# The skip term D x of a Mamba2 layer: from TensorE's diagonal matmuls to a multiply on VectorE and an add on GpSimd

## The chip, the cores and the metric

The kernel runs on all 8 cores of one Trainium2 chip. Its time is the device time of the slowest core in microseconds; the runs of the kernel before have a median of 465.25 us (464.61 to 465.63, 3 runs).

## What is computed

Two transformer-like layers over 2048 tokens of width 256. The first is a Mamba2 mixer (8 heads of 64, state 64) beside a linear mixing of the same normalised input; the second is grouped attention beside a mixture of experts. The change is in the mixer's inner term:

```python
y = _chunked_ssd(x, dt, A, Bm, Cm)
y = y + x * D[None, None, :, None]
y = y.reshape(b, l, D_INNER)
y = y * jax.nn.silu(z)
y = y * jax.lax.rsqrt(jnp.mean(y * y, axis=-1, keepdims=True) + EPS) * norm_w
return y @ W_out.T
```

Here x is the convolved and activated input (512 channels), D one number for each head of 64 channels, and z the gate.

## The kernel before, in words

Every core computes the whole first layer, since the scan runs over all tokens; the second layer is divided among the cores. The first part, `mixer_phase`, takes the tokens in 16 chunks of 128 (index c), four chunks to a block of 512 (index b; j is the chunk's place in its block). Each engine has its own program, written out by hand, and the engines meet at semaphores. The main loop of each runs over c; places 1 to 3 in an iteration are where TensorE's loop inserts the projections of later blocks and other side work (`slots`), which go through two PSUM banks in turn.

In iteration c, TensorE runs `chunk_back(c)`: the state's part of the output (L1276, bank B_YO), the skip term (L1280), the head matmuls (L1285, both into bank B_YD), and the state's update (L1289). Then come the transposes of the chunk before's gated output (L1295, into B_YO, so they wait for `yoff_in`: VectorE must have read the bank at L959), side work, `chunk_front(c + 1)` (L1262, L1263, and the transposes of x, L1266, into bank B_XTR), exponents' inputs (L1252, L1254), the output projection of the chunk before (L1303), and the transposes of a normalised row (L1210, which waits for VectorE's L990).

VectorE in iteration c: `y_sum(c)` (L959 multiplies B_YO by the decay into yv, L963 adds B_YD, and counts up `own_in`), `next_state(c)` (L968), `chunk_rows(c + 1)` (L939 and L940 read B_CB; L944 multiplies B_XTR by dt into xdt, and counts up `xdt_ready`), `chunk_weights(c + 1)` (L951, the product of the decay matrices with cb), `second_norm(c - 2)` (L990), the convolution taps of the next block (L863; six for j = 0, six behind three short operations L929 to L932 for j = 1, three for j = 2), and `row_done(c - 1)` (L976 to L984).

GpSimd in iteration c: `gate(c)` (L550, yv times the activated z, waits for `own_in`), two short steps each for the scale of the output (L554, L556) and of the second norm (L561, L563; `rstd2_ready`, for which L990 waits), then `weigh(c + 1)` (L537, xdt times the decay, and L540, the state times the decay). ScalarE activates, exponentiates and copies out of PSUM.

The skip term is four matmuls for each chunk: x, laid out with channels on partitions, is the stationary operand, and a diagonal block of D the moving one. The matrix `skip_diag` is built once, on GpSimd, at the start:

```python
nc.gpsimd.tensor_tensor(skip_diag[:], ident[:].unsqueeze(1).broadcast_to([P, KI, P]), d_skip[:].unsqueeze(2).broadcast_to([P, KI, P]),
                        ALU.mult).then_inc(diag_set, 1)
```

Of the kernel before, what the change touches and what calls it, by code (L numbers as in the profile page):

```python
# [16 lines left out]
ALU = mybir.AluOpType  # L17
# [298 lines left out]
def mixer_phase(nc, a, s):  # L316

    ctx = ExitStack()
    with ctx:
# [38 lines left out]
        def half_of(parts, q):  # L358
# [21 lines left out]
        scan = sb("scan", [P, 2 * NH * P + 4 * DI])  # L380
        skip_diag = sb("skip_diag", [P, KI, P])
        factors = scan[:].rearrange("p (r n) -> p r n", r=RANK)
        lmat = scan[:, 0:2 * NH * P].rearrange("p (a n) -> p a n", a=2)
        xdt, xw = (scan[:, (4 + i) * DI:(5 + i) * DI] for i in range(2))
        yv = sb("yv", [P, 2, DI])
# [26 lines left out]

        xn_hi, ring_act, xc_ready, dt_exp, l_ready, diag_set, ss_ready, yT_ready, v_out, rope_hi = (sem(n) for n in (
            "xn_hi", "ring_act", "xc_ready", "dt_exp", "l_ready", "diag_set", "ss_ready", "yT_ready", "v_out", "rope_hi"))

        ring_dve, xn_ready, conv_step, conv_done, halo_done, dt_step, dt_abs, dA_ready, cb_ready, xdt_ready, m_ready, yoff_in, own_in, \
            state_ready, x_done, ln_step, xn2_ready = (sem(n) for n in (
                "ring_dve", "xn_ready", "conv_step", "conv_done", "halo_done", "dt_step", "dt_abs", "dA_ready", "cb_ready", "xdt_ready", "m_ready",
                "yoff_in", "own_in", "state_ready", "x_done", "ln_step", "xn2_ready"))

# [53 lines left out]
        def _(pool):  # L474
# [16 lines left out]
            def first_scale(tiles, stats_done, steps_before):  # L491
# [19 lines left out]
            first_scale(slice(0, CH), 2, 0)  # L511
            pool.wait_ge(small_in, 16)
            nc.gpsimd.tensor_tensor(skip_diag[:], ident[:].unsqueeze(1).broadcast_to([P, KI, P]), d_skip[:].unsqueeze(2).broadcast_to([P, KI, P]),
                                    ALU.mult).then_inc(diag_set, 1)
            pool.wait_ge(xn_ready, CH)
# [109 lines left out]
        def _(act):  # L625
# [61 lines left out]
            def conv_silu(b, k):  # L687
# [129 lines left out]
        def _(dve):  # L817
# [116 lines left out]
            def chunk_rows(n):  # L934
# [225 lines left out]
        def _(pe):  # L1160
# [96 lines left out]
            def chunk_front(n):  # L1257
# [11 lines left out]
            def chunk_back(c):  # L1269
# [48 lines left out]
            def maxima_ahead(chunks):  # L1318

                for u in chunks:  # L1320
                    if u == 0:
                        pe.wait_ge(ring_act, taken_by_act("qa", 0, 0))
                        pe.wait_ge(ring_dve, taken_by_dve("kd", 0, 1))
                        pe.wait_ge(own_set, 1)
                        pe.wait_ge(xdt_ready, NC)
                    elif u == 1:
                        pe.wait_ge(own_in, NC)
                    elif u == 2:
                        pe.wait_ge(yT_ready, NC)
                    else:  # L1330
                        pe.wait_ge(s.max_out, chunks_left(u))
# [717 lines left out]
def layout(inputs):  # L2049
# [5 lines left out]
    def rows(w, k):  # L2055
# [68 lines left out]
```

## Time and profile before

| what | value |
| --- | --- |
| median of the runs | 465.25 us (464.61 to 465.63) |
| the profiled execution's own time | 468.05 us |
| its span on the slowest core (core 0) | 466.3 us |
| spans of the other cores | 461.3 to 463.1 us |
| TensorE busy | 434.8 us (93%) |
| VectorE busy | 309.1 us (66%) |
| ScalarE busy | 223.6 us (48%) |
| GpSimd busy | 195.2 us (42%) |

The profile is of one execution, and the views are of core 0 unless a row says otherwise. PE is TensorE, DVE VectorE, ACT ScalarE, POOL GpSimd. Busy time is time in which an engine works on an instruction; idle time ahead of an instruction is put down to what released it. The mixer's main loop runs from about 53 us to 304 us, the second layer after it.

### The profile page before, as it was taken

How to read it: one execution, taken by the hardware profiler on the slowest of the kernel's cores; microseconds unless marked ns; L12 is line 12 of the kernel's file. 1: busy time of each engine (PE TensorE's matmuls, PEld its weight loads, DVE VectorE, ACT ScalarE, POOL GpSimd, SP SyncE). 2: the span in 40 equal slices, each digit the busy share in tenths (PEclk: the TensorE clock that was granted, in tenths of full speed). 3: DMA queues.
4: the chain of work that ended last, by engine and by line, in shares of the span. 5: the costliest groups of instructions: out<-in, count | busy, mean ns of one | idle time of the engine just before them, and what ended most of it. 6: DMA issues, size and time to landing. Idle time of an engine off the chain costs nothing. (4 is left out here: it accounts for less than half of the span.)

```text
span 466.3 us, 8694 instructions; the slowest of 8 cores (461.3 to 466.3 us)
## 1 busy us (share of the span) xinstructions
PE 434.8 (93%) x3100; PEld 320.3 (69%) x3100; DVE 309.1 (66%) x658; ACT 223.6 (48%) x472; POOL 195.2 (42%) x239
## 2 busy tenths in 40 slices
PE   5899989989999999998889989988999999999996
PEld 2665766667777777776667668866677777676774
DVE  3596577966686886769455664479766666666532
ACT  2246434328453366352293323446555555555652
POOL 6230332942245426434446563343244444444420
PEclk9689999979999999999899999999999999999998
DMA  7910000000000000000000000032111221213000
GB/s 204 324 42 14 0 1 1 2 1 1 1 0 0 2 2 0 1 0 2 0 1 1 1 0 2 0 123 71 35 40 65 69 78 61 75 64 99 4 2 25
DMA packets 7788, 16.52 MB, mean 35 GB/s; under 512 B 1217, under 2 KB 4162, under 8 KB 7618
## 3 DMA queue, kind: packets, MB, share of 16 engines
q1 hardware_dynamic: 7600, 15.93, 10.9%
q8 instruction: 26, 0.43, 0.4%
q14 instruction: 16, 0.13, 0.1%
q10 hardware_dynamic: 146, 0.03, 0.0%
HBM read 15.70 MB, written 0.26 MB: 34 GB/s over the span
## 5 line engine op out<-in xcount | busy, mean ns | idle before, releaser
L209 DVE TENSOR_REDUCE part_max<-psum 128x1 f32<-128x512 f32 (+1 forms) x80 | 49.0, 631 | 28.5 <-PE psum L196 20.9
L1822 ACT ACTIVATE probs<-psum 128x512 f32<-128x512 f32 (+1 forms) x80 | 44.2, 553 | 47.5 <-PE psum L1688 27.0
L550 POOL TENSOR_TENSOR zs<-yv,zs 128x512 f32<-128x512 f32 x16 | 20.7, 1291 | 101.3 <-DVE yv L963 99.0
L1604 POOL TENSOR_TENSOR ex_lo<-ex_raw,ex_hi 128x768 fp32r<-128x768 f32 x22 | 40.7, 1849 | 45.9 <-ACT ex_hi L1794 45.9
L863 DVE SCALAR_TENSOR_TENSOR conv<-pre,small,conv 128x512 f32<-128x512 f32 x60 | 51.0, 905 | 0.3
L537 POOL TENSOR_TENSOR scan<-scan,decay 128x512 f32<-128x512 f32 x16 | 28.1, 1754 | 36.5 <-DVE scan L944 36.5
L103 PE MATMUL psum<-stage 128*128 128x512 f32 (+1 forms) x80 | 36.0, 450 | 4.1 <-DVE stage L845 3.8
L719 ACT ACTIVATE yT<-psum 128x512 f32<-128x512 f32 x16 | 9.5, 596 | 57.4 <-PE psum L1295 57.4
L1702 PE MATMUL psum<-probs,values 128*32 128x128 f32 (+3 forms) x768 | 35.0, 256 | 0.0
L105 PE MATMUL psum<-stage 128*128 128x512 f32 (+1 forms) x80 | 33.0, 412 | 0.0
L104 PE MATMUL psum<-stage 128*128 128x512 f32 (+1 forms) x80 | 32.9, 412 | 0.0
L1621 POOL TENSOR_TENSOR h_lo<-gated,h_hi 128x256 fp32r<-128x256 f32 x22 | 16.1, 734 | 38.3 <-ACT h_hi L1870 38.3
L714 ACT ACTIVATE scan<-psum 128x512 f32<-128x512 f32 x32 | 19.1, 598 | 27.1 <-PE psum L1254 27.0
L1303 PE MATMUL psum<-wo,yT 128*128 128x256 f32 x128 | 30.5, 381 | 0.0
L1285 PE MATMUL psum<-scan 128*128 128x64 f32 x256 | 30.3, 272 | 0.0
L1285 PEld LDWEIGHTS psum<-scan 128*128 128x128 f32 x256 | 29.9, 192 | 0.0
L103 PE MATMUL psum<-xo_hi,ex_hi 128*128 128x256 f32 x88 | 29.1, 331 | 0.2 <-DVE qT L1969 0.2
L1702 PEld LDWEIGHTS psum<-probs,values 128*32 128x32 f32 x768 | 16.2, 108 | 15.9 <-issue 12.8
L1303 PEld LDWEIGHTS psum<-wo,yT 128*128 128x128 f32 x128 | 23.7, 190 | 3.1
L1987 DVE SCALAR_TENSOR_TENSOR xn<-psum,comb,xn 128x256 f32<-128x256 f32 x44 | 19.1, 476 | 9.7 <-PE psum L105 9.7
L104 PE MATMUL psum<-xo_lo,ex_hi 128*128 128x256 f32 x88 | 24.8, 282 | 0.0
L105 PE MATMUL psum<-xo_hi,ex_lo 128*128 128x256 f32 x88 | 24.7, 281 | 0.0
(284 smaller groups left out, 1160.6 us busy)
## 6 DMA issues: line engine op xcount, KB each, us to landing
ex_raw<-in_experts SPq DMA_DIRECT2D x22, 384.0 KB, 3.0
scan<-in_factors SPq DMA_DIRECT2D x1, 2048.0 KB, 16.0
x<-in_u SPq DMA_DIRECT2D x3, 512.0 KB, 17.1
xc<-in_w_xbc SPq DMA_DIRECT2D x1, 640.0 KB, 9.5
zs<-in_w_zdt SPq DMA_DIRECT2D x1, 520.0 KB, 7.3
x<-in_u SPq DMA_DIRECT2D x2, 256.0 KB, 3.1
wo<-in_w_out SPq DMA_DIRECT2D x1, 512.0 KB, 17.1
k_parts<-in_w_own SPq DMA_DIRECT2D x1, 274.0 KB, 6.4
```

Of the source, the lines that this page charges most:

```text
L103: nc.tensor.matmul(out, w_hi, m_hi, start=first, stop=False)
L104: nc.tensor.matmul(out, w_hi, m_lo, start=False, stop=False)
L105: return nc.tensor.matmul(out, w_lo, m_hi, start=False, stop=last)
L209: nc.vector.tensor_reduce(s.part_max[:, p % 2, sp % SPH, first // BANK:first // BANK + 1], s.psum[:, MAX_BANKS[u], 0:w], AX, ALU.max).then ...
L537: nc.gpsimd.tensor_tensor(heads_of(xw), heads_of(xdt), decay[:, b % 2, 1, heads_at(n)].unsqueeze(2).broadcast_to([P, NH, HD]), ALU.mult).t ...
L550: nc.gpsimd.tensor_tensor(zs[:, b % 2, j, :], yv[:, c % 2, :], zs[:, b % 2, j, :], ALU.mult).then_inc(y_ready, 1)
L863: nc.vector.scalar_tensor_tensor(conv[:, n, :], pre[:, n, w:w + BLK], conv_w[:, n, w:w + 1], conv[:, n, :], ALU.mult, ALU.add).then_inc(co ...
L1285: i = nc.tensor.matmul(psum[:, B_YD, here], lmat[:, c % 2, h * P:(h + 1) * P], xdt[:, here], start=False, stop=h == NH - 1)
L1303: i = nc.tensor.matmul(psum[:, B_CB, 0:D], yT[:, c % 2, k, :], wo[:, k, :], start=k == 0, stop=k == KI - 1)
L1604: nc.gpsimd.tensor_tensor(w_lo[:, e % WRING, :], w_raw[:, e % RAWS, :], w_hi[:, e % WRING, :].bitcast(F32), ALU.subtract).then_inc(w_lo_re ...
L1702: i = nc.tensor.matmul(psum[head * OW:(head + 1) * OW, B_PV, P - w // GQ:P], vst[:, g, j, :], pr[:, :, head, :], start=j == 0, stop=j == ( ...
L1822: nc.scalar.activation(probs[:, n % PRING, 0:w], psum[:, B_S + n % 2, 0:w], ACT.Exp, scale=float(DH) ** -0.5).then_inc(prob_ready, 1)
```

## The change

The skip matmuls, `skip_diag` and its semaphore go. VectorE, in `chunk_rows`, multiplies the same PSUM bank of x transposed once more, by D in place of dt, into one of two new buffers xd. GpSimd, in `gate`, adds xd to yv in place, waits for that, and gates as before. D is now laid out once for each head instead of once for each channel. The head matmuls start their PSUM region themselves. The bank of x transposed, TensorE's next transposes and the first scores of the second layer wait for `xd_ready` instead of `xdt_ready`. ScalarE, which overwrites xc for a later block, waits for the transposes of x instead of the head matmuls.

```diff
-SMALL = (NH, NH, KI, XT * TAPS, XT, KI, NH + 4)
+SMALL = (NH, NH, NH, XT * TAPS, XT, KI, NH + 4)
...
-        skip_diag = sb("skip_diag", [P, KI, P])
-        xdt, xw = (scan[:, (4 + i) * DI:(5 + i) * DI] for i in range(2))
+        xdt, xw, *xd = (scan[:, (4 + i) * DI:(5 + i) * DI] for i in range(4))
...
-            pool.wait_ge(small_in, 16)
-            nc.gpsimd.tensor_tensor(skip_diag[:], ident[:].unsqueeze(1).broadcast_to([P, KI, P]), d_skip[:].unsqueeze(2).broadcast_to([P, KI, P]),
-                                    ALU.mult).then_inc(diag_set, 1)
...
             def gate(c):
                 b, j = c // CH, c % CH
                 pool.wait_ge(own_in, c + 1)
+                pool.wait_ge(xd_ready, c + 1)
+                nc.gpsimd.tensor_tensor(yv[:, c % 2, :], yv[:, c % 2, :], xd[c % 2], ALU.add).then_inc(y_step, 1)
+                pool.wait_ge(y_step, c + 1)
...
-                    wait(act, ydiag_mm, CH * (b - 1))
+                    wait(act, xtr_mm, CH * (b - 1))
...
                 nc.vector.tensor_tensor(heads_of(xdt), heads_of(psum[:, B_XTR, :]), dt[:, n // CH % 2, heads_at(n)].unsqueeze(2).broadcast_to([P, NH, HD]),
                                         ALU.mult).then_inc(xdt_ready, 1)
+                wait(dve, y_step, n - 1)
+                nc.vector.tensor_tensor(heads_of(xd[n % 2]), heads_of(psum[:, B_XTR, :]), d_skip.unsqueeze(2).broadcast_to([P, NH, HD]),
+                                        ALU.mult).then_inc(xd_ready, 1)
...
-                wait(pe, xdt_ready, n)
+                wait(pe, xd_ready, n)
                 for k in range(KI):
                     i = nc.tensor.transpose(psum[:, B_XTR, k * P:(k + 1) * P], xc[:, b % 2, k, tok], ident[:])
...
-                pe.wait_ge(diag_set, 1)
                 wait(pe, own_in, c)
-                for k in range(KI):
-                    nc.tensor.matmul(psum[:, B_YD, k * P:(k + 1) * P], xc[:, b % 2, k, tok], skip_diag[:, k, :], start=k == 0, stop=False)
                 pe.wait_ge(m_ready, c + 1)
                 pe.wait_ge(xdt_ready, c + 1)
                 for h in range(NH):
                     here = slice(h * HD, (h + 1) * HD)
-                    i = nc.tensor.matmul(psum[:, B_YD, here], lmat[:, c % 2, h * P:(h + 1) * P], xdt[:, here], start=False, stop=h == NH - 1)
+                    i = nc.tensor.matmul(psum[:, B_YD, here], lmat[:, c % 2, h * P:(h + 1) * P], xdt[:, here], start=True, stop=True)
...
-                        pe.wait_ge(xdt_ready, NC)
+                        pe.wait_ge(xd_ready, NC)
```

VectorE's instructions from the sum of chunk 5 to the first taps behind it, before (`scan` is the buffer of lmat, xdt, xw and xd):

```order
L963 TENSOR_TENSOR yv<-psum,yv 128x512
L968 TENSOR_TENSOR state<-psum,state_d 64x512
L939 COPY btok<-psum 128x64
L940 TENSOR_TENSOR cb<-psum,upto 128x128
L944 TENSOR_TENSOR scan<-psum,dt 128x512
L951 TENSOR_TENSOR scan<-scan,cb 128x1024
L990 TENSOR_SCALAR xn<-x,mv,rstd 128x256
L929 SCALAR_TENSOR_TENSOR cum_part<-cum_high,small,cum_part 128x128
```

And the same piece now:

```order
L965 TENSOR_TENSOR yv<-psum,yv 128x512
L970 TENSOR_TENSOR state<-psum,state_d 64x512
L938 COPY btok<-psum 128x64
L939 TENSOR_TENSOR cb<-psum,upto 128x128
L943 TENSOR_TENSOR scan<-psum,dt 128x512
L946 TENSOR_TENSOR scan<-psum,small 128x512
L953 TENSOR_TENSOR scan<-scan,cb 128x1024
L992 TENSOR_SCALAR xn<-x,mv,rstd 128x256
L928 SCALAR_TENSOR_TENSOR cum_part<-cum_high,small,cum_part 128x128
```

The multiply by D (L946) stands between the one by dt and the product with cb.

GpSimd's instructions of one iteration, before:

```order
L550 TENSOR_TENSOR zs<-yv,zs 128x512
L554 TENSOR_TENSOR yvar<-ss,eps 128x1
L556 TENSOR_TENSOR yr<-yvar,neg_half 128x1
L561 TENSOR_TENSOR var<-mv,eps 128x1
L563 TENSOR_TENSOR rstd<-var,neg_half 128x1
L537 TENSOR_TENSOR scan<-scan,decay 128x512
L540 TENSOR_TENSOR state_d<-state,decay 64x512
```

And now:

```order
L543 TENSOR_TENSOR yv<-yv,scan 128x512
L549 TENSOR_TENSOR zs<-yv,zs 128x512
L553 TENSOR_TENSOR yvar<-ss,eps 128x1
L555 TENSOR_TENSOR yr<-yvar,neg_half 128x1
L560 TENSOR_TENSOR var<-mv,eps 128x1
L562 TENSOR_TENSOR rstd<-var,neg_half 128x1
L533 TENSOR_TENSOR scan<-scan,decay 128x512
L536 TENSOR_TENSOR state_d<-state,decay 64x512
```

The add (L543) is the first of the iteration, and all six others stand behind it.

TensorE's instructions around the head matmuls, before:

```order
L1276 MATMUL psum<-state,cT 128x512
L1280 MATMUL psum<-skip_diag,xc 128x128 x4
L1285 MATMUL psum<-scan 128x64 x8
L1289 MATMUL psum<-scan,btok 64x512
L1295 MATMUL psum<-ident,zs 128x128 x4
```

And now:

```order
L1278 MATMUL psum<-state,cT 128x512
L1284 MATMUL psum<-scan 128x64 x8
L1288 MATMUL psum<-scan,btok 64x512
L1294 MATMUL psum<-ident,zs 128x128 x4
L103 MATMUL psum<-stage 128x512
```

The four skip matmuls are gone and nothing else on TensorE has moved.

## Rows read from the trace of the kernel before

**Rows 1.** The page: span, and the engines' busy time, share, instructions.

```profile
span 466.3 us, 8694 instructions; the slowest of 8 cores (461.3 to 466.3 us)
...
PE 434.8 (93%) x3100; PEld 320.3 (69%) x3100; DVE 309.1 (66%) x658; ACT 223.6 (48%) x472; POOL 195.2 (42%) x239
```

**Rows 2.** Groups by line, VectorE: busy us, mean ns | idle us before, releaser.

```profile
L944 DVE TENSOR_TENSOR scan<-psum,dt 128x512 f32<-128x512 f32 x16 | 11.1, 691 | 0.7 <-PE psum L1266 0.7
L963 DVE TENSOR_TENSOR yv<-psum,yv 128x512 f32<-128x512 f32 x16 | 11.1, 691 | 18.1 <-PE psum L1285 17.3 <-DVE yv L959 0.5
```

**Rows 3.** TensorE's waits, whole span: us in total, times, longest.

```profile
PE psum L1295 <- DVE yv L959: 7.3, 4, 3.2
...
PE psum L1210 <- issue: 2.2, 2, 1.3
...
PE psum L1262 <- ACT xc L698: 1.9, 2, 1.1
...
PE psum L1229 <- ACT xn2T L639: 0.9, 1, 0.9
```

**Rows 4.** Groups by line, GpSimd, columns as in rows 2.

```profile
L550 POOL TENSOR_TENSOR zs<-yv,zs 128x512 f32<-128x512 f32 x16 | 20.7, 1291 | 101.3 <-DVE yv L963 99.0 <-issue 2.4
```

**Rows 5.** Windows, cores 0 and 2: length, busy time of engines, clock third from end.

```profile
core 0: us, PE busy (x) PEld busy (x) DVE busy (x) ACT busy (x) POOL busy (x), PEclk, DMA share, GB/s
87.70:108.00 20.30, 17.59 (x84) 13.26 (x84) 16.29 (x25) 4.86 (x11) 10.41 (x12) 0.83 0.00 0
...
234.30:246.70 12.40, 10.65 (x63) 7.54 (x63) 6.74 (x13) 11.56 (x23) 7.15 (x11) 1.00 0.01 2
...
84.90:102.50 17.60, 14.90 (x84) 11.21 (x84) 15.72 (x23) 4.86 (x11) 10.41 (x12) 1.00 0.00 0
...
228.40:242.40 14.00, 12.26 (x64) 8.83 (x62) 6.68 (x12) 11.55 (x22) 8.18 (x13) 0.88 0.01 2
```

**Rows 6.** Timeline of TensorE, chunk 3: start us, us, instruction.

```profile
108.90 1.05 PE L1280 MATMUL psum<-skip_diag,xc 128*128 128x128 f32 x8
109.79 1.90 PE L1285 MATMUL psum<-scan 128*128 128x64 f32 x16
111.62 1.07 PE L1289 MATMUL psum<-scan,btok 128*64 128x512 f32 x2
```

**Rows 7.** Timeline of VectorE, chunk 5 to 6; idle time before in brackets.

```profile
146.24 0.23 DVE L939 COPY btok<-psum 128x64 f32<-128x64 f32 x1 [2.61 <-PE psum L1263]
...
147.19 1.22 DVE L951 TENSOR_TENSOR scan<-scan,cb 128x1024 f32<-128x1024 f32 x1
148.32 1.13 DVE L990 TENSOR_SCALAR xn<-x,mv,rstd 128x256 f32<-128x256 f32 x1
149.38 1.13 DVE L929 SCALAR_TENSOR_TENSOR cum_part<-cum_high,small,cum_part 128x128 f32<-128x128 f32 x1
```

**Rows 8.** Two lines of VectorE: durations ns min/median/max, first and last start.

```profile
L863 DVE SCALAR_TENSOR_TENSOR conv<-pre,small,conv x60: 722/744/1826, 25.6 to 219.8; 128x512 f32<-128x512 f32 x60
...
L990 DVE TENSOR_SCALAR xn<-x,mv,rstd x16: 399/1126/1136, 102.0 to 302.3; 128x256 f32<-128x256 f32 x16
```

**Rows 9.** Timeline of GpSimd, chunk 5 to 6.

```profile
147.35 1.95 POOL L537 TENSOR_TENSOR scan<-scan,decay 128x512 f32<-128x512 f32 x1 [1.80 <-DVE scan L944]
149.27 1.08 POOL L540 TENSOR_TENSOR state_d<-state,decay 64x512 f32<-64x512 f32 x1
```

**Rows 10.** Timeline of all engines, chunk 14 to 15.

```profile
275.70 1.52 POOL L563 TENSOR_TENSOR rstd<-var,neg_half 128x1 f32<-128x1 f32 x1
277.19 1.04 POOL L537 TENSOR_TENSOR scan<-scan,decay 128x512 f32<-128x512 f32 x1
277.34 1.05 DVE L990 TENSOR_SCALAR xn<-x,mv,rstd 128x256 f32<-128x256 f32 x1 [0.51 <-POOL rstd L563]
...
278.48 0.30 PE L1210 MATMUL psum<-ident,xn 128*128 128x128 f32 x1 [1.29 <-issue]
```

**Rows 11.** Timeline of all engines, chunk 6 to 7.

```profile
162.17 0.55 POOL L563 TENSOR_TENSOR rstd<-var,neg_half 128x1 f32<-128x1 f32 x1
162.22 1.22 DVE L951 TENSOR_TENSOR scan<-scan,cb 128x1024 f32<-128x1024 f32 x1
```

More of the change, by code:

```diff
@@ L411, in mixer_phase @@
             "ring_mm", "seg_mm", "xtr_mm", "cb_mm", "ydiag_mm", "yoff_mm", "state_mm", "ytr_mm", "out_mm"))
-        xn_hi, ring_act, xc_ready, dt_exp, l_ready, diag_set, ss_ready, yT_ready, v_out, rope_hi = (sem(n) for n in (
-            "xn_hi", "ring_act", "xc_ready", "dt_exp", "l_ready", "diag_set", "ss_ready", "yT_ready", "v_out", "rope_hi"))
-        ring_dve, xn_ready, conv_step, conv_done, halo_done, dt_step, dt_abs, dA_ready, cb_ready, xdt_ready, m_ready, yoff_in, own_in, \
+        xn_hi, ring_act, xc_ready, dt_exp, l_ready, ss_ready, yT_ready, v_out, rope_hi = (sem(n) for n in (
+            "xn_hi", "ring_act", "xc_ready", "dt_exp", "l_ready", "ss_ready", "yT_ready", "v_out", "rope_hi"))
+        ring_dve, xn_ready, conv_step, conv_done, halo_done, dt_step, dt_abs, dA_ready, cb_ready, xdt_ready, m_ready, yoff_in, own_in, xd_ready, y_step, \
             state_ready, x_done, ln_step, xn2_ready = (sem(n) for n in (
                 "ring_dve", "xn_ready", "conv_step", "conv_done", "halo_done", "dt_step", "dt_abs", "dA_ready", "cb_ready", "xdt_ready", "m_ready",
-                "yoff_in", "own_in", "state_ready", "x_done", "ln_step", "xn2_ready"))
+                "yoff_in", "own_in", "xd_ready", "y_step", "state_ready", "x_done", "ln_step", "xn2_ready"))
         seg_ready, xw_ready, state_dec, zs_ready, y_ready, pow_step, yr_ready, rstd2_ready, rope_step, rope_done = (sem(n) for n in (
@@ L2066, in layout @@
         "small": np.ascontiguousarray(np.concatenate(
-            [*(np.broadcast_to(f("L0_attn_" + n), (P, NH)) for n in ("dt_bias", "A_log")), np.repeat(f("L0_attn_D"), HD).reshape(KI, P).T,
+            [*(np.broadcast_to(f("L0_attn_" + n), (P, NH)) for n in ("dt_bias", "A_log", "D")),
              f("L0_attn_conv_w").reshape(XT, P, TAPS).transpose(1, 0, 2).reshape(P, XT * TAPS), f("L0_attn_conv_b").reshape(XT, P).T,
```

## The prediction

> **What bounds the kernel now.** I read the page first: the cores lie between 461.3 and 466.3 us, core 0 is the slowest, and on it TensorE is busy for 93% of the span, VectorE for 66%, GpSimd for 42% [rows 1]. A count by share would say that TensorE sets the time and that its work should go elsewhere. That is an average, so I went through the 16 chunks of the mixer one by one, with three questions: what TensorE waits for, what VectorE waits for, and where the clock falls.
>
> VectorE's sum L963 waits for TensorE's head matmuls 17.3 us in all [rows 2]; this happens in 12 chunks, by 0.5 to 1.9 us. There TensorE is the later of the two, and binds. In the other four, chunks 1, 2, 6 and 10, it is TensorE that waits: its transposes L1295 wait for VectorE's L959, 7.3 us in four waits (0.9, 2.7, 0.5 and 3.2) [rows 3]. Two shorter kinds of waits matter too: L1210 twice (it needs VectorE's L990), and L1262 and L1229 for ScalarE, of which 1.9 - 1.1 = 0.82 and 0.93 us lie behind chunk 11 [rows 3]. GpSimd waits 101.3 us ahead of its gate [rows 4], so it has room on the whole, but not everywhere, as the last chunks show.
>
> The clock: from the start of chunk 2 to that of chunk 3, core 0 took 20.30 us at a granted clock of 0.83, core 2 took 17.60 us at 1.00, for the same work. From chunk 11 to 12 core 0 took 12.40 us at 1.00 and core 2 14.00 us at 0.88 [rows 5]. Ahead of these stretches TensorE had waited 2.7 us in one piece, and 0.82 and 0.93 us in two. So a stretch at the lower level (1.2 GHz in place of 2.4) costs 14.00 - 12.40 = 1.6 us in the one place and 20.30 - 17.60 = 2.7 in the other. A wait of TensorE can cost twice, and does on one core and not on another.
>
> **The change, part by part.**
>
> *Skip matmuls.* The first of a chunk's skip matmuls starts at 108.90, the first head matmul at 109.79 [rows 6]: 0.89 us. Sixteen chunks make 14.2 us, if TensorE binds in all.
>
> *The multiply on VectorE.* L944 is the same operation on the same bank with another factor: 0.691 us [rows 2]. It stands ahead of L951, L990 and the convolution taps, and TensorE's L1295 of the next chunk waits for what follows them (L959).
>
> *The add on GpSimd.* The gate L550, which reads and writes the same amount, takes 1.291 us [rows 4]. The add starts when own_in comes, and while it runs VectorE does L968 and waits for TensorE (2.61 us at L939 in chunk 5 [rows 7]). It costs nothing itself. It moves all that GpSimd has queued behind: with the step to the semaphore 1.37 us for the gate, the powers L556 and L563, L537 and L540. The gate's result is wanted only a chunk later.
>
> *Who holds whom.* L863 takes 0.744 us in the median and up to 1.826, L990 0.399 and up to 1.136 [rows 8]: the long ones start while a GpSimd operation of some size is in progress, and end about 0.2 us less than their own length after it. In chunk 5, L537 starts 0.16 us after L951 and takes 1.95 us, where it takes 1.04 with nothing in its way [rows 7, 9, 10]. So whichever of the two starts first holds the other off. L951 itself was held in none of the 16 chunks: 1.22 us here as in chunk 6 [rows 7, 11]. But it always started ahead of L537; now the new multiply stands between xdt_ready and L951, and an idle GpSimd will start L537 first. I take the price from the taps: L951 is held. The Trainium skill, page SBUF — State Buffer, section "Who interferes with whom", states the same as a lock: a VectorE instruction with two SBUF inputs and a GpSimd instruction that reads SBUF exclude each other, the first to issue holding it to its end. The trace agrees for the large operations and not for the powers on one column: in chunk 6 L951 started 0.05 us after L563 and still took 1.22 us [rows 11]. By the page's rule chunks 6 and 12 to 14 would each lose some 0.4 us more, by the row nothing; I take the row.
>
> *Chunk 5 to 6, walked.* The products of xdt end at 147.27. L537 starts at 147.35 as before and ends at 148.39 (1.04). The multiply runs until 147.9 beside it; L951 is held and ends at 149.4 (148.4 before). L540 follows, to 150.35; L990 behind it ends at 150.55 and L929 at 150.9, where it ended at 150.51 [rows 7, 9]. So VectorE loses 0.3 us, not 0.69: the multiply lies beside an operation of GpSimd that used to hold L990.
>
> *The same walk for the others.* Chunk 0 to 1: L951 ends 1.0 later and no hold is saved behind it: +1.0. Chunk 1 to 2: L537 was already late, +0.7. Chunks 5 and 9: +0.3 each. In chunks 2 to 4, 7 and 8 VectorE is 0 to 0.7 later and TensorE 0.89 earlier; between L959 and L1295 lie VectorE's wait at L963, 0.7 to 1.2 us there, and the 1.07 us of L1289 [rows 6]: some 1.6 to 2.1 to spare, so TensorE still binds.
>
> *Chunks 6 and 12 to 14.* Here VectorE reaches L951 early, and GpSimd, 1.37 us later, is still at its powers. In chunk 14, L563 took 1.52 us behind L951, L990 waited 0.51 us for it and ran 1.05 us beside L537, and TensorE waited 1.29 us for L990 [rows 10]. With the shift L556 too falls behind L951: L990 ends 1.35 us later in chunk 14, 0.35 in 13 (where it was late by other work), and TensorE's L1210 by 0.5 in 12 and 0.45 in 6 after what it had to spare.
>
> *Chunk 11* saves nothing: L1262 of chunk 12 waits for xc at the end of a chain on ScalarE that begins ahead of the skip matmuls, so 0.82 us of wait becomes 1.7.
>
> *The rest.* skip_diag's single operation on GpSimd lies in a wait for a weight copy; ScalarE's earlier release of xc waits for a chunk long done; the table of four more columns is one small transfer. Nothing each.
>
> **The sum**, against the profiled execution, 468.05 us:
> - chunks 0, 3, 4, 5, 8, 9, 12: 7 x 0.89 = 6.2 saved, 0.2 of it lost at L1210 in chunk 2;
> - chunks 1, 2, 6, 10: 1.0 + 0.7 + 0.3 + 0.3 = 2.3 lost;
> - chunks 7, 13, 14, 15: 3.56 saved less 0.45 + 0.5 + 0.35 + 1.35 = 0.9 saved;
> - chunk 11: 0.
>
> That is 4.6 us saved at an unchanged clock. But each wait of TensorE for VectorE grows by 0.89 and by what VectorE lost: 0.9 to 2.8 in chunk 1, 2.7 to 4.3 in 2, 0.5 to 1.7 in 6, 3.2 to 4.4 in 10; 1.75 to 2.6 after chunk 11, and 1.3 to 2.6 in 14. The cost of that is bounded from below by nothing, and above by 9.2 us: a long stretch (2.7) in chunk 1 and a short one (1.6) in each of 6, 10, 11 and 14, with core 0 already paying chunk 2. I take 4.3: a wait like chunk 2's old one cost core 0 and spared core 2 [rows 5], and the time is the slowest core's, so 1.6 for chunk 1; half of that, 0.8, for 6, 11 and 14 each; 0.3 for 10. Net 0.3 saved: 467.75 for an execution like the profiled one. That one stands 2.8 above the median of the runs, 465.25, so I predict **464.9 us**. A measurement of this kernel can tell about 0.2%, 0.93 us, from no change.
>
> **Rivals.**
> - *The clock holds.* The new waits of 1.7 to 2.8 us fall so that the granted clock stays up. For it: core 2 passed chunk 2's 2.7 us at 1.00 [rows 5]. Against: neither core 0 nor core 2 passed both chunk 2 and chunk 11. 465.25 - 4.6 = 460.6.
> - *The clock falls behind every grown wait*: one mechanism, in chunks 1, 6, 10, 11 and 14. It decides if even the shortest of them, chunk 6's 1.7 us, is followed by a stretch at the lower level. For it: on core 2 such a stretch followed the waits behind chunk 11, 1.75 us together, and the slowest of eight cores counts. Against: on core 0 none followed the same waits [rows 5]. 465.25 - 4.6 + 9.2 = 469.9, slower.
> - *TensorE binds throughout*, VectorE and GpSimd have room by their shares: 465.25 - 14.2 = 451.0. Against it stand the four waits of L1295 [rows 3].
> - That the matmuls stay, or that they move elsewhere, is excluded by the order of the instructions.
>
> **How the numbers follow.** Forecast 0.43, its own range 463.0 to 466.8 (1.9 us either way, for the half clock stretches that I counted at half). Clock holds 0.27, clock falls everywhere 0.23, TensorE throughout 0.07. The range 460 to 469 leaves out the last, and the outer part of the falling clock: under 0.2. Faster: 0.27 + 0.07 + 0.11 of the forecast's own; same 0.22; slower 0.23 less the little that ends near no change, and 0.10 of the forecast's: 0.33.
>
> **What would show it.** TensorE busy falls by 17 us in the lines view (the skip group gone) while the idle time ahead of its transposes of y rises from 7.3 to about 13 us. In chunk 5 to 6 GpSimd's product with the decay starts ahead of VectorE's product with cb, takes 1.04 us, and the latter 1.7 to 1.8. The add takes 1.3 us. Chunks 4, 5 and 9 begin 0.9 us sooner after their predecessors; the stretch from chunk 1 to 2 shows a clock below one on several cores. I am wrong if L951's successor keeps 1.22 us everywhere, if the wait of chunk 6 stays under a microsecond, or if the granted clock of the cores rises.

## The result, and the profile after

The changed kernel takes 472.58 us (median of four executions, 471.12 to 472.97), the kernel before 464.93 beside it (463.5 to 465.63): a ratio of 1.0163, interval 1.013 to 1.0196. It is slower by 7.65 us; 464.9 was forecast, and 469 was the end of the range. Later runs fell on other chips, on some of which pairs of cores ran at a lower clock for most of the span whatever the kernel; such executions are left out below, and where a kernel has no others, the spans of its remaining cores are given. Stage lengths at a full clock agree between the chips to 0.1 us, whole times do not: the kernel before took 464.8 us on one of them and 467.8 on another.

The page of the changed kernel (its line numbers are shifted by up to four: L1278 is the old L1276, L1284 the old L1285, L1294 the old L1295, L953 the old L951, L533 and L536 the old L537 and L540; L946 is the new multiply, L543 the new add):

```profile
span 470.6 us, 8470 instructions; the slowest of 8 cores (465.3 to 470.6 us)
PE 430.2 (91%) x2972; PEld 311.7 (66%) x2972; DVE 319.0 (68%) x674; ACT 223.9 (48%) x472; POOL 214.1 (45%) x254
```

Against [rows 1] TensorE has 128 matmul records fewer (each of the 64 skip matmuls leaves two), and yet is busy for only 4.6 us less: what remains runs slower. Its waits, core 3 (us in total, times, longest):

```profile
PE psum L1294 <- DVE yv L961: 12.1, 4, 4.4
...
PE psum L1212 <- issue: 5.2, 5, 2.7
PE psum L1264 <- ACT xc L697: 2.8, 2, 1.7
...
PE psum L1182 <- ACT key_pj L679: 2.1, 2, 1.1
```

The waits for VectorE's y product went from 7.3 to 12.1 us, those ahead of the xn2 transposes from 2.2 to 5.2, that for xc from 1.9 to 2.8 [rows 3]. The last line is new to the argument: the first matmul of the mixed rows in chunks 3 and 7 waits for ScalarE, 1.1 us each. In the kernel before, core 0, it was 0.4:

```profile
PE psum L1180 <- ACT key_pj L680: 0.8, 2, 0.4
```

The new instructions cost what was expected (groups by line: busy, mean ns | idle before). The hold of L953 that the prediction walked through is there too. The second block shows it in timelines (start, length) of VectorE and GpSimd on core 5, a line of each in chunk 1 to 2, then chunk 5 to 6:

```profile
L953 DVE TENSOR_TENSOR scan<-scan,cb 128x1024 f32<-128x1024 f32 x16 | 25.6, 1597 | 0.0
...
L946 DVE TENSOR_TENSOR scan<-psum,small 128x512 f32<-128x512 f32 x16 | 10.9, 680 | 0.0
...
L543 POOL TENSOR_TENSOR yv<-yv,scan 128x512 f32<-128x512 f32 x16 | 20.3, 1272 | 99.2 <-DVE yv L965 96.6 <-issue 2.6
```

```profile
79.88 1.21 DVE L953 TENSOR_TENSOR scan<-scan,cb 128x1024 f32<-128x1024 f32 x1
...
79.37 1.64 POOL L495 TENSOR_TENSOR rstd<-rstd,neg_half 128x8 f32<-128x8 f32 x1
...
144.05 0.68 DVE L946 TENSOR_TENSOR scan<-psum,small 128x512 f32<-128x512 f32 x1
144.65 1.75 DVE L953 TENSOR_TENSOR scan<-scan,cb 128x1024 f32<-128x1024 f32 x1
146.31 1.13 DVE L992 TENSOR_SCALAR xn<-x,mv,rstd 128x256 f32<-128x256 f32 x1
147.36 0.34 DVE L928 SCALAR_TENSOR_TENSOR cum_part<-cum_high,small,cum_part 128x128 f32<-128x128 f32 x1
...
144.26 1.05 POOL L533 TENSOR_TENSOR scan<-scan,decay 128x512 f32<-128x512 f32 x1
145.26 2.02 POOL L536 TENSOR_TENSOR state_d<-state,decay 64x512 f32<-64x512 f32 x1
```

In chunk 5 to 6 GpSimd's L533 starts first and takes 1.05, VectorE's L953 is held to 1.75, and L928 takes 0.34 where its counterpart L929 took 1.13 [rows 7]. So far the walk holds. In chunk 1 to 2 a power on eight columns, L495, was in progress when L953 started, and L953 took 1.21.

Where the time went shows in windows from the start of one chunk's L1278 to the next (length, busy time of the engines, third from the end the granted clock; 1.00 is 2.4 GHz, 0.50 is 1.2). Core 3, the slowest; shown are the stages of chunks 2 to 4, 6, 7, 10, 11 and all from chunk 15 on:

```profile
84.90:106.10 21.20, 16.54 (x76) 12.19 (x76) 17.21 (x27) 4.93 (x11) 12.28 (x13) 0.84 0.00 0
106.10:123.40 17.30, 16.23 (x83) 11.74 (x82) 12.21 (x35) 12.01 (x21) 6.98 (x8) 0.90 0.00 1
123.40:137.00 13.60, 13.60 (x74) 9.99 (x73) 10.18 (x19) 6.53 (x17) 6.95 (x8) 1.00 0.01 1
...
151.50:168.30 16.80, 14.74 (x83) 10.83 (x82) 14.30 (x24) 5.41 (x15) 7.28 (x9) 1.00 0.01 2
168.30:185.50 17.20, 16.13 (x84) 11.73 (x82) 12.23 (x36) 11.98 (x22) 9.50 (x14) 0.90 0.00 1
...
213.60:234.20 20.60, 16.19 (x73) 11.97 (x73) 14.30 (x23) 4.46 (x11) 8.34 (x10) 0.83 0.00 1
234.20:249.00 14.80, 12.71 (x57) 8.36 (x55) 8.80 (x14) 11.56 (x23) 9.51 (x14) 0.77 0.00 1
...
281.00:470.60 189.60, 180.88 (x1745) 133.10 (x1743) 114.71 (x268) 98.22 (x210) 73.67 (x78) 0.97 0.16 50
```

The kernel before, core 2, chunks 3 and 4:

```profile
102.50:118.20 15.70, 15.28 (x92) 11.35 (x90) 10.53 (x31) 12.05 (x22) 5.64 (x7) 1.00 0.00 1
118.20:132.70 14.50, 14.50 (x82) 10.89 (x81) 11.19 (x23) 6.54 (x17) 5.67 (x7) 1.00 0.01 1
```

Chunk 4 has its 0.9 us, and chunks 5, 8 and 9 likewise. But the clock is below one in five stages and in the tail (all that follows the start of chunk 15). The other cores show the same with other stages: chunk 1 on five cores (16.8 us, 0.90; 15.2 on the rest), chunk 2 on all, chunk 3 on four, chunk 10 and 11 on all, chunk 14 on seven (13.1 to 13.3 us at 0.74; 10.7 on core 3, where it fell at the start of the tail). In the kernel before, only the stage of chunk 10 was below one on all cores.

So there were two theories. **C**, the clock: the waits that grew let TensorE fall to its lower level, and that is the loss. **V**, the path: VectorE and GpSimd have become the bound, and the clock only follows.

### The profile page after: what moved, and what is told of

It reads as the page before. It is cut to its first block and busy times, and to the rows that moved or that the text cites. A ratio compares the mean times of both kernels' runs of the same rounds, so it can differ in the third digit from the quotient of the medians.

```text
span 470.6 us, 8470 instructions; the slowest of 8 cores (465.3 to 470.6 us)
## 1 busy us (share of the span) xinstructions
PE 430.2 (91%) x2972; PEld 311.7 (66%) x2972; DVE 319.0 (68%) x674; ACT 223.9 (48%) x472; POOL 214.1 (45%) x254
## 5 line engine op out<-in xcount | busy, mean ns | idle before, releaser
L543 POOL TENSOR_TENSOR yv<-yv,scan 128x512 f32<-128x512 f32 x16 | 20.3, 1272 | 99.2 <-DVE yv L965 96.6
L862 DVE SCALAR_TENSOR_TENSOR conv<-pre,small,conv 128x512 f32<-128x512 f32 x60 | 49.4, 879 | 0.3
L103 PE MATMUL psum<-stage 128*128 128x512 f32 (+1 forms) x80 | 35.8, 447 | 2.8 <-DVE stage L844 2.4
L1284 PEld LDWEIGHTS psum<-scan 128*128 128x128 f32 x256 | 32.4, 199 | 7.7 <-issue 7.4
L1302 PE MATMUL psum<-wo,yT 128*128 128x256 f32 x128 | 34.3, 416 | 0.0
L713 ACT ACTIVATE scan<-psum 128x512 f32<-128x512 f32 x32 | 19.2, 599 | 31.5 <-PE psum L1256 31.4
L105 PE MATMUL psum<-stage 128*128 128x512 f32 (+1 forms) x80 | 32.5, 406 | 0.0
L104 PE MATMUL psum<-stage 128*128 128x512 f32 (+1 forms) x80 | 32.4, 406 | 0.0
L1284 PE MATMUL psum<-scan 128*128 128x64 f32 x256 | 31.7, 279 | 0.0
L103 PE MATMUL psum<-xo_hi,ex_hi 128*128 128x256 f32 x88 | 29.1, 331 | 0.2 <-DVE qT L1968 0.2
L1302 PEld LDWEIGHTS psum<-wo,yT 128*128 128x128 f32 x128 | 26.6, 213 | 4.1
L536 POOL TENSOR_TENSOR state_d<-state,decay 64x512 f32<-64x512 f32 x16 | 27.6, 1728 | 0.0
L533 POOL TENSOR_TENSOR scan<-scan,decay 128x512 f32<-128x512 f32 x16 | 16.7, 1043 | 24.0 <-DVE scan L943 23.9
L953 DVE TENSOR_TENSOR scan<-scan,cb 128x1024 f32<-128x1024 f32 x16 | 25.6, 1597 | 0.0
## 6 DMA issues: line engine op xcount, KB each, us to landing
x<-in_u SPq DMA_DIRECT2D x3, 512.0 KB, 17.9
```

What stands on the lines that cost most here:

```text
L103: nc.tensor.matmul(out, w_hi, m_hi, start=first, stop=False)
L104: nc.tensor.matmul(out, w_hi, m_lo, start=False, stop=False)
L105: return nc.tensor.matmul(out, w_lo, m_hi, start=False, stop=last)
L536: nc.gpsimd.tensor_tensor(heads_of(state_d[:]), heads_of(state[0:NS, :]), decay[0:NS, b % 2, 2, heads_at(n)].unsqueeze(2).broadcast_to([NS ...
L862: nc.vector.scalar_tensor_tensor(conv[:, n, :], pre[:, n, w:w + BLK], conv_w[:, n, w:w + 1], conv[:, n, :], ALU.mult, ALU.add).then_inc(co ...
L953: nc.vector.tensor_tensor(lm, lm, cb[:].unsqueeze(1).broadcast_to([P, NH, P]), ALU.mult).then_inc(m_ready, 1)
```

## The experiments

**Waits filled.** The changed kernel, and the kernel before, with matmuls of no use in TensorE's waits (bf16, into a bank that is idle there). Place 0 stands ahead of the transposes of y, 1 ahead of the next chunk's front, 2 ahead of the transposes of xn2:

```
+ def fill_wait(c, place):
+     if (c, place) in DUMMIES:
+         pe.wait_ge(l_ready, 2 * min(c + 2, NC))
+         keep_warm(DUMMIES[c, place], B_SEG)
...
  if c < NC:
      chunk_back(c)
+ fill_wait(c, 0)
  if 0 <= c - 1 < NC:
      y_transposed(c - 1)
```

The changed kernel, with these numbers by chunk and place in the loop:

```
+ DUMMIES = {(1, 0): 5, (2, 0): 14, (6, 0): 5, (10, 0): 14, (11, 1): 5, (14, 2): 5}
```

> The changed kernel with matmuls of no use (bf16, 128x512, into the idle bank B_SEG) set in TensorE's waits: 5 in chunk 1, 14 in chunk 2, 5 in chunk 6, 14 in chunk 10, 5 ahead of chunk 12's front, 5 ahead of the last transposes of xn2; about 0.22 us each, so 1.1 of 1.8 us, 3.0 of 4.1, 1.1 of 1.7, 3.0 of 4.4 and so on. Theory C (the clock): what the change lost beyond its sum is TensorE at its lower level behind the grown waits. The waits end when they did, the clock is 1.00 in stages 2, 3, 7, 10, 11 and 14 on all cores, and the time falls from 472.6 by 8 to 12 us, to 460 to 464. Theory V (the path of VectorE and GpSimd): the late y sum, the held product with cb and the longer chain set the time by themselves and the clock only follows; nothing that TensorE does meanwhile helps: 471 to 474.

The kernel before, with fewer of them:

```
+ DUMMIES = {(2, 0): 9, (10, 0): 11, (11, 1): 3, (14, 2): 3}
```

> The kernel before with the same matmuls in its own waits: 9 in chunk 2, 11 in chunk 10, 3 ahead of chunk 12's front, 3 ahead of the last transposes of xn2. Theory C: the stretches at 0.83 and 0.88 that the cores show behind chunks 2, 10 and 11 go, each core's two to three of them at 1.6 to 2.7 us: 460 to 462.5 instead of 465. Theory V: 465, as the waits are as long.

Measured: 461.2 to 461.9 us for the changed kernel (three executions), median 461.6, 461.4 to 462.8 for the one before (four), median 461.8; the unaltered kernel before had 464.8 on that chip (one execution). Windows of the changed kernel with filled waits, core 2, the same stages as above and, ahead of the last line, chunk 14:

```profile
84.10:103.30 19.20, 17.33 (x91) 11.56 (x90) 16.77 (x25) 5.00 (x11) 12.26 (x13) 1.00 0.00 1
103.30:118.90 15.60, 14.53 (x83) 10.41 (x81) 11.54 (x33) 11.95 (x21) 7.00 (x8) 1.00 0.00 0
118.90:132.50 13.60, 13.60 (x74) 9.99 (x72) 11.19 (x23) 6.54 (x17) 6.96 (x8) 1.00 0.01 1
...
147.00:163.80 16.80, 15.90 (x87) 11.21 (x86) 14.30 (x24) 5.39 (x15) 7.32 (x9) 1.00 0.00 1
163.80:179.50 15.70, 14.62 (x84) 10.51 (x82) 11.68 (x32) 12.04 (x22) 9.57 (x14) 1.00 0.00 1
...
207.50:225.50 18.00, 16.76 (x89) 11.32 (x87) 13.78 (x23) 4.56 (x11) 8.42 (x10) 1.00 0.00 1
225.50:238.10 12.60, 10.82 (x61) 7.05 (x59) 8.15 (x13) 11.75 (x23) 8.58 (x12) 1.00 0.00 1
...
259.50:272.10 12.60, 12.35 (x58) 8.72 (x56) 6.89 (x13) 2.05 (x7) 8.87 (x13) 0.73 0.00 1
272.10:458.50 186.40, 177.70 (x1743) 130.86 (x1743) 115.86 (x268) 98.28 (x210) 73.27 (x78) 0.99 0.17 51
sum 409.00, PE 387.06 PEld 279.38 DVE 287.73 ACT 201.06 POOL 197.61; mean PE 24.19 PEld 17.46 DVE 17.98 ACT 12.57 POOL 12.35
```

The last line is the way from the start of chunk 0 to the end. The kernel before with filled waits, core 2, chunk 2 and the same way:

```profile
83.80:101.40 17.60, 16.93 (x93) 12.04 (x92) 15.71 (x24) 4.90 (x11) 10.38 (x12) 1.00 0.00 0
...
sum 409.00, PE 392.16 PEld 289.69 DVE 276.36 ACT 200.81 POOL 178.25; mean PE 24.51 PEld 18.11 DVE 17.27 ACT 12.55 POOL 11.14
```

The dependences are the same, more work is done, and 11.0 us are gone: theory C. Chunk 6, whose clock had not fallen, keeps its 16.8 to the digit; each of the others is shorter by what its clock gives. The expectation that the clock would be 1.00 in all these stages missed in two places. Chunk 14 is still low on seven cores (12.6 to 14.2; 10.6 on core 0, where the clock held), and core 0 fell in chunk 7 (17.2 at 0.90). The runs also give the path at a held clock: from the start of chunk 0 to the end, 409.0 us here, 407.0 without the 2.0 of chunk 14, against 409.0 in the kernel before with filled waits. **At a clock of 1.00 the change saves 2.0 us**, where 4.6 were forecast; the rest of the way to 472.6 is the clock.

**Waits as long as before.** A rival remained: that filling a wait to the brim does something else. So the waits of the changed kernel were only cut back to about the length that they had in the kernel before. From here on place 3 stands ahead of the mixed rows, 4 behind the next chunk's front, and places 2 and 4 fill bank B_YD once VectorE has read it:

```
- DUMMIES = {(1, 0): 5, (2, 0): 14, (6, 0): 5, (10, 0): 14, (11, 1): 5, (14, 2): 5}
+ DUMMIES = {(1, 0): 4, (2, 0): 6, (3, 3): 3, (6, 0): 5, (7, 3): 3, (10, 0): 5, (11, 1): 4, (13, 2): 2, (14, 2): 6}
```

> The changed kernel with just so many matmuls of no use that the waits are as long as in the kernel before: 4 in chunk 1 (1.8 back to 0.9), 6 in chunk 2 (4.1 to 2.7), 3 each ahead of the mixed rows in chunks 3 and 7 (1.1 to 0.4), 5 in chunk 6, 5 in chunk 10 (4.4 to 3.2), 4 ahead of chunk 12's front, 2 and 6 ahead of the transposes of xn2 in chunks 13 and 14. Stage by stage, where the clock was 1.00 in both, the changed kernel is 2.2 us shorter than the one before. Theory C (the growth of the waits lowered the clock, nothing else did): the granted clock is that of the kernel before, with one or two low stretches per core, and the time is 465 - 2.2, 462 to 464. Theory R (the clock falls for another reason, as VectorE's and GpSimd's extra work, whatever TensorE waits): low stretches in 4 to 6 stages per core as in the changed kernel, 469 to 473.

Measured: 463.54, 463.54 and 463.51 us. The waits for VectorE are 0.8, 2.8, 0.5 and 3.2 us. The cores have one to three low stretches each, where the kernel before has two on each. Theory C again; R would have left 469 or more.

**The saving part alone.** The kernel before without the skip matmuls (its output then lacks the term x D), with its waits as they come, and filled:

```
- for k in range(KI):
-     nc.tensor.matmul(psum[:, B_YD, k * P:(k + 1) * P], xc[:, b % 2, k, tok], skip_diag[:, k, :], start=k == 0, stop=False)
```

> The kernel before without the 64 skip matmuls and with nothing in their place (the term x D is left out of the output). VectorE and GpSimd do what they did. The waits of chunks 1, 2, 6 and 10 and the one behind chunk 11 take up 0.89 each, so 11 x 0.89 = 9.8 us are saved at an unchanged clock. Theory C: the grown waits (1.8, 3.6, 1.4, 4.1, 2.6) pull the clock down by themselves, on some cores: 458 to 463. Theory V: it is the multiply and the add that make the kernel slower, so without them the saving stands whole: 454 to 456.5.

> The kernel before without the skip matmuls (the term x D is left out of the output) and with the waits of TensorE filled with matmuls of no use: the part of the change that saves, alone and with the clock held. If TensorE's 0.89 us came off every chunk it would be 461.8 - 14.2 = 447.6. By the stages of the run without skip matmuls, where their clock was 1.00: chunks 0, 4, 5, 8, 9, 12, 13, 14 save 0.9 each, the last chunk and what follows 1.3, chunks 1, 2, 3, 6, 7, 10 and 11 nothing, as L1293 waits for VectorE, L1180 and L1262 for ScalarE: 8.5 saved, 453 to 454.5. The changed kernel with filled waits had 461.75, of which 2 to 3.7 is a low stretch left in chunk 14; so the multiply and the add would cost 5 to 6.5 at a clock of 1.00.

Measured: 460.98 us unfilled (one execution; cores of the others span 456.8 to 462.4), 453.78 filled (453.64 to 453.85; ratio to the kernel before on that chip 0.9709, 0.9686 to 0.9733). The 460.98 lie in C's range and not in V's: with work removed and none added, the clock costs 7.2 us (two chips compared), where it costs the kernel before 3.2. Unfilled, core 2, waits and the stages of chunks 2, 3 and 7:

```profile
PE psum L1293 <- DVE yv L959: 10.8, 4, 4.1
...
PE psum L1180 <- ACT key_pj L680: 2.2, 2, 1.1
```

```profile
83.40:103.80 20.40, 16.79 (x77) 12.44 (x76) 16.30 (x25) 4.95 (x11) 10.41 (x12) 0.83 0.00 0
103.80:119.40 15.60, 14.51 (x84) 10.39 (x82) 10.12 (x29) 11.95 (x22) 5.64 (x7) 1.00 0.00 1
...
163.40:180.60 17.20, 16.11 (x83) 11.75 (x81) 10.90 (x32) 11.96 (x21) 8.17 (x13) 0.90 0.00 1
```

Chunk 3 takes 15.6 us at a full clock with the matmuls gone, as with them, and there is no multiply and no add in this kernel. The wait for ScalarE's key_pj grows from 0.4 to 1.1 us and ends 11.4 us after the start of the stage in both kernels, so it takes the whole saving. Filled, all stages of the mixer's chunks 0 to 14 are at 1.00, and from chunk 0 to the end it takes 400.5 us (core 2):

```profile
sum 400.50, PE 386.05 PEld 278.36 DVE 275.94 ACT 200.68 POOL 178.73; mean PE 24.13 PEld 17.40 DVE 17.25 ACT 12.54 POOL 11.17
```

So at a held clock the matmuls were worth 8.5, and the multiply and the add together cost 407.0 - 400.5 = 6.5.

**The multiply alone, the add alone**, each set into the kernel before, with a result that nobody reads:

```
+ nc.vector.tensor_tensor(heads_of(xd[n % 2]), heads_of(psum[:, B_XTR, :]), dt_bias.unsqueeze(2).broadcast_to([P, NH, HD]), ALU.mult).then_inc(xd_ready, 1)
```

> The kernel before with the multiply alone added on VectorE behind L944 (with dt_bias in place of D, into a buffer that nobody reads); the skip matmuls stay and GpSimd does what it did. Theory H: L951 is held by GpSimd's L537 in most chunks and takes 1.7; VectorE loses 1.0 in chunk 0, 0.7 in 1, 0.3 to 0.9 in 6 and 10, and TensorE all of it in waits of 1.8, 3.4, 0.8 to 1.4 and 3.5 to 4; 2 to 3 us at a clock of 1.00, and with the clock that falls behind chunk 1's and 6's waits 468 to 471. Theory W' (the multiply lies beside GpSimd's product that used to hold L990, and costs 0.3 in every chunk): 466 to 467.

```
+ nc.gpsimd.tensor_tensor(xd[c % 2], yv[:, c % 2, :], yv[:, c % 2, :], ALU.add).then_inc(y_step, 1)
+ pool.wait_ge(y_step, c + 1)
```

> The kernel before with the add alone in GpSimd's gate (yv + yv into a buffer that nobody reads, and the wait for it ahead of the gate's product); skip matmuls and VectorE as before. By the prediction's step: chunks 0 to 11 unchanged but for 0 to 0.45 in chunk 6; L990 (second norm) late by 0 to 0.5 in 12, 0.35 in 13, 1.35 in 14, so that the stages of 12, 13, 14 are 11.1 to 11.5, 11.5 and 11.5 where they were 11.0, 11.2, 10.2; 1.5 to 2.5 us, and 1.6 to 2.5 more where the clock falls behind chunk 14's wait: 467 to 470. Rival (GpSimd has room, the add is hidden): 465.

The multiply: cores 2 and 3 of the profiled execution span 464.9 and 465.1, cores of the others 465.0 to 469.4. From chunk 0 on, core 2 takes 415.8 against 412.1 on core 1 of the kernel before, whose clock fell in the same two stages: 3.7 us, as theory H had it in chunks 0 (0.9), 2 (1.0), 6 (0.5) and 10 (0.3), but with 1.0 in chunk 13 that nobody expected, and chunk 1's wait stayed at 0.9. The add: 471.9 (470.9 to 472.7) against 467.8 on the same chip, ratio 1.0095 (1.007 to 1.012). Chunks 12, 13 and 14 take 11.3, 11.5 and 11.3, as the prediction's step says; but the add was not harmless in chunks 2 (20.1 for 19.2 at a like clock, wait 3.6 for 2.7) and 6 (16.7 for 16.0). In chunk 1 to 2, VectorE and GpSimd, core 3 of this kernel:

```profile
79.70 0.34 DVE L931 SCALAR_TENSOR_TENSOR cum_part<-cum_high,small,cum_part 128x128 f32<-128x128 f32 x1
80.09 1.07 DVE L933 TENSOR_SCALAR cum_high<-cum_part,small 128x128 fp32r<-128x128 f32 x1
81.08 3.08 DVE L934 TENSOR_SCALAR seg_left<-cum_part,small 128x128 fp32r<-128x128 f32 x1
...
80.04 1.04 POOL L537 TENSOR_TENSOR scan<-scan,decay 128x512 f32<-128x512 f32 x1
81.04 1.03 POOL L540 TENSOR_TENSOR state_d<-state,decay 64x512 f32<-64x512 f32 x1
82.04 2.04 POOL L526 TENSOR_TENSOR seg_right<-cum_high,small 128x512 fp32r<-128x512 f32 x2
```

VectorE's L934 (0.33 in the kernel before) starts 0.04 us behind the first of three products that GpSimd runs without a gap, and ends only behind the third. So a shift of some 1 us in GpSimd's queue can decide who holds whom: in the changed kernel, with add and multiply, the same instruction (L931 there) takes 0.34.

**Where the multiply stands.** Behind the product with cb, so that L533 finds it started:

```
  nc.vector.tensor_tensor(lm, lm, cb[:].unsqueeze(1).broadcast_to([P, NH, P]), ALU.mult).then_inc(m_ready, 1)
+ wait(dve, y_step, n - 1)
+ nc.vector.tensor_tensor(heads_of(xd[n % 2]), heads_of(psum[:, B_XTR, :]), d_skip.unsqueeze(2).broadcast_to([P, NH, HD]), ALU.mult).then_inc(xd_ready, 1)
```

> The changed kernel with the new multiply moved behind the product with cb (L953), which so starts ahead of GpSimd's L533 again and takes 1.22 us in all chunks; L533 takes 1.9 to 2.0. Theory V: the hold was the price, VectorE's y sum is 0.3 to 0.7 sooner in chunks 1, 2, 6 and 10, and the time falls by 3 us or more, to 466 to 469.5. Theory C: the waits shrink by under 0.7 us and the clock falls behind them as before: 471 to 473; but where a wait drops below what the clock bears, a core may keep it, which would bring 2 us.

Measured: cores 0, 1, 4 and 5 of the profiled execution span 461.6 to 465.0, against 465.3 to 470.6 in the changed kernel. The product takes 1.22 in the median (up to 1.52). The stages of chunks 0 and 6 are 0.5 and 0.4 shorter (18.9, 16.4), at a full clock; those of chunks 2 and 10, at like clocks (0.91 and 0.92), 1.0 to 2.0 and 0.4 shorter. C's forecast of 471 to 473 does not fit these spans, some 4 us shorter; V expected 3 us or more. So the multiply's place has a price of its own, 2.3 to 3.3 us in these four stages, but not that of 7.65. Inside VectorE's wait for the head matmuls instead, behind the product of the state term:

```
+ dve.wait_ge(xtr_mm, c + 1)
+ wait(dve, y_step, c - 1)
+ nc.vector.tensor_tensor(heads_of(xd[c % 2]), heads_of(psum[:, B_XTR, :]), d_skip.unsqueeze(2).broadcast_to([P, NH, HD]), ALU.mult).then_inc(xd_ready, 1)
  dve.wait_ge(ydiag_mm, c + 1)
  dve.wait_ge(yoff_in, c + 1)
```

> The changed kernel with the multiply moved into VectorE's wait for the head matmuls, between the product of the state term (L961) and the sum (L965) of the same chunk. Theory H (the multiply's place ahead of the product with cb, held by L533, is what lengthens VectorE's way to L961): the waits of L1294 are those of the kernel before without skip matmuls, 1.8, 3.6, 1.4, 4.1; the product with cb takes 1.22 everywhere; at a clock of 1.00 the stages of chunks 0, 2, 6 and 10 are 0.5 to 0.9 shorter than in the changed kernel; the time is that of the part without skip matmuls, 461, and 1 to 1.5 for chunk 14: 461 to 464. Theory W (0.7 us more on VectorE costs it wherever it stands): waits of 4.1 and 4.4 as in the changed kernel, 470 to 473.

Measured: 467.38 and 471.65 us. Chunk 0 is 18.5 as forecast, the waits are 1.8, 2.5 to 3.5, 1.4 to 1.9 and 4.3 to 5.0; theory H is right on the stages of chunks 0 and 2 (18.0 to 18.1 at 0.91, 20.2 to 20.5 in the changed kernel), not on 6, which keeps its 16.8 (17.3 on core 2) though its wait shrank, nor on 10, and wrong on the time, for the clock fell in four to six stages of each core. Theory W's 470 to 473 fits the time no worse: only the stages tell the two apart. With the waits filled too:

```
+ DUMMIES = {(1, 0): 6, (2, 0): 14, (3, 3): 3, (6, 0): 5, (7, 3): 3, (10, 0): 17, (11, 1): 6, (11, 4): 3, (12, 2): 2, (13, 2): 4, (14, 2): 6}
```

> Both: the multiply in VectorE's wait, and matmuls of no use in TensorE's: 6 in chunk 1, 14 in chunk 2, 3 each in 3 and 7, 5 in 6, 17 in 10, 6 and 3 ahead of and in chunk 12's front end, 2, 4, 6 ahead of the transposes of xn2 in chunks 12 to 14. Theories C and H together: the clock is 1.00 in all stages of the mixer; against the kernel before with filled waits (461.8) chunks 0, 4, 5, 8, 9, 12, 13 save 0.5 to 0.9 each and the tail 1.2: 454.5 to 457.5. If either falls: 459 or more.

Measured: 458.4, 458.6, 459.1 and 460.6 us, 1 to 3 above what was expected. Chunk 3 still fell on three cores (17.2 at 0.90), and chunks 6, 9 and 10 take up to 17.4, 14.8 and 18.6 us. I put the latter down to chunks 6 and 10, in which VectorE has no wait to put the multiply into. There it was moved behind the product with cb:

```
+ SKIP_EARLY = (6, 10)
...
+ if c not in SKIP_EARLY:
+     skip_product(c)
  dve.wait_ge(ydiag_mm, c + 1)
...
  chunk_weights(c + 1)
+ if c + 1 in SKIP_EARLY:
+     skip_product(c + 1)
```

> As the version with the multiply in VectorE's wait and filled waits (458.9), but for chunks 6 and 10, where VectorE has no such wait, the multiply stands behind the product with cb of the chunk, and the fillers are sized anew (10 in chunk 2, 15 in 10, 2 more ahead of the xn2 transposes of chunks 2 and 6, 9 in 14). If the multiply there delayed VectorE's sum L965 and so the second norm: chunk 6 from 16.8 to 17.4 back to 16.4, chunk 9 from 14.8 to 14.5, chunk 10 from 18.6 to 17.6 to 17.9; 1.5 us in all, 456.5 to 458. If not: 458.9 as before.

Measured: 458.0 us (457.76 to 458.44) against 467.8 for the kernel before on the same chip, ratio 0.98 (0.9779 to 0.9821). Chunk 6 takes 16.9 and 10 takes 18.4, not the 16.4 and 17.9 hoped for, chunk 9 is back at 14.5 on seven cores; so the reason given for 6 and 10 is not shown. The way from chunk 0 to the end is below that of the kernel before with filled waits, 404.7 (core 3) against 409.0, and so is the time, 458.0 against 461.8, though on another chip:

```profile
sum 404.70, PE 388.59 PEld 279.02 DVE 284.05 ACT 201.00 POOL 198.57; mean PE 24.29 PEld 17.44 DVE 17.75 ACT 12.56 POOL 12.41
```

## Why the prediction was wrong

Its sum was 4.6 saved, 4.3 given back to the clock. Measured are 2.0 saved at a held clock, so 7.65 + 2.0 = 9.7 given back. The times say nearly the same, 9.9: the kernel before loses 464.93 - 461.77 = 3.16 to the clock, the changed one 472.58 - 459.56 = 13.02 (459.56 is 461.56, the filled median, less the 2.0 that chunk 14 still lost). By its steps:

- **Durations of the new work**: right. 0.680 and 1.272 us for 0.691 and 1.291.
- **Who holds whom**: right in chunk 5 to 6, where VectorE lost 0.33 (0.3 forecast). The Trainium skill, page SBUF — State Buffer, section "Who interferes with whom", would have L953 of chunk 1 held by a power that GpSimd had begun 0.5 us before. The trace does not agree: there L953 took 1.21, as the row of chunk 6 had it [rows 11].
- **The waits of L1294**: right, 4.1, 1.7 and 4.4 for 4.3, 1.7 and 4.4, but for chunk 1, 1.8 for 2.8. VectorE's lateness there met TensorE earlier, in two waits of 0.4 in chunk 0 (at L1182 and L103), so that chunk 0 saved nothing and chunk 1 lost nothing: the sum is the same.
- **"TensorE still binds"** in chunks 3 and 7: failed. 1.8 us were counted as saved and none was. I had looked for VectorE's sum and the transposes of y, but not at the next wait behind them; it was 0.4 us for ScalarE, and no group of mine held that row.
- **Chunks 2 and 14**: chunk 2 lost 1.6 in all for 0.9 (0.7 and the 0.2 at L1210) (19.2 for 17.6 at a full clock): in the kernel with filled waits there is a wait of 0.8 ahead of its xn2 transposes, where 0.2 was counted. Chunks 12, 13, 14: -0.3, -0.5, +0.4 for -0.4, -0.5, +0.5. Chunk 6 lost 0.9 for 0.75, chunk 11 some 0.2 for nothing.
- **The clock term**: failed, and it is what decided the sign. I bounded it by 9.2 (its terms, 2.7 and four times 1.6, add up to 9.1) and took 4.3: 1.6 for chunk 1, half a short stretch each for 6, 11 and 14, 0.3 for 10, and nothing for chunk 2, as core 0 paid there already. The 9.7 measured lie above even the bound. Chunk 1's 1.6 is right, on five cores. On core 3 chunk 2 costs 2.0, chunk 3 1.7, 7 1.6, 10 2.6, 11 2.2 and the tail 3.2 above the filled kernel. Chunk 14 costs 2.5 to 2.7 on the seven others. Chunk 6, where my rival of the falling clock put its deciding point, cost nothing on any core, though its wait was the 1.7 forecast. Some of the stretches lay in stages that I had not counted: 3 and 7, behind the 1.1 us wait for ScalarE, and the tail. Those in 10 (on core 3; 1.4 to 1.5 on the others) and 14 cost 2.6 and 2.5 where my price was 1.6, before any halving. And the stretch in chunk 14 does not follow the wait that I had priced there. On core 0 chunk 13's wait, 1.26 us (0.91 before), ends at 265.4, the clock is low from about 267 to 274, and chunk 14's own wait ends only at 278.6. With chunk 13's wait cut to 0.67 us, in the run with waits as long as before, no core fell in chunk 14.

None of the three signs that I had named for my being wrong came. TensorE's busy time did not fall by 17 us, but by 4.6: the removal was right, and part of the rest ran at the lower level.

## What to carry to other kernels

Work taken off the engine that is busiest is worth only what its next wait does not take back; list that next wait for each stage, on all engines that feed it, before counting the stage as saved. If TensorE's clock has fallen behind waits in any row of the kernel before, keep the worst row on the slowest core inside the range: halving the short stretches gave 4.3 us where 9.7 were measured. Filling TensorE's waits with matmuls of no use into an idle bank is a cheap test of whether a loss is the clock's, and here also a cure: 3.2 us on the kernel before, 11.0 on the changed one.

## What was not expected of the hardware

The clock fell behind single waits shorter than those that I had argued from (2.7 us in one piece, 0.82 and 0.93 in two). In the changed kernel with filled waits, core 7 waits 1.26 us ahead of L1214 at 258.65 and is then at the lower level for some 10 us (windows of 2 us, columns as above):

```profile
256.00:258.00 2.00, 1.40 (x6) 0.61 (x4) 1.40 (x5) 0.56 (x2) 1.92 (x4) 1.00 0.00 0
258.00:260.00 2.00, 1.34 (x7) 0.88 (x8) 1.56 (x4) 1.21 (x6) 2.00 (x4) 0.86 0.00 0
260.00:262.00 2.00, 2.00 (x8) 1.47 (x7) 0.69 (x1) 0.00 (x0) 1.41 (x3) 0.50 0.00 0
...
266.00:268.00 2.00, 2.00 (x10) 1.79 (x10) 0.68 (x1) 0.60 (x1) 1.87 (x3) 0.50 0.00 0
268.00:270.00 2.00, 2.00 (x10) 1.96 (x9) 1.56 (x4) 0.29 (x2) 1.62 (x4) 0.58 0.00 0
```

Core 0 of the same execution has the same wait (1.25 us) and stays at 1.00, and chunk 6's 1.7 us let no core of the changed kernel fall. What sets the two apart stays open: no run varied the place of a single wait. And the hold is not confined to operations with two large inputs: L934 has one of 128x128 beside per-partition scalars, and took 3.08 us for 0.33. The Trainium skill, page SBUF — State Buffer, section "Who interferes with whom", names `tensor_scalar` among the operations that can take the pair of ports shared with GpSimd, if its operands allow it; this row agrees.
